# Dense experts turned inside out: blocks outside, experts inside, down weights stationary

### What does this kernel compute?

```python
def _mlp(h, wg, wu, wd):
    return jax.nn.silu(h @ wg) * (h @ wu) @ wd
...
vals, idx = jax.lax.top_k(probs, K)                     # K = 2 of E = 16
vals = vals / (jnp.sum(vals, axis=-1, keepdims=True) + 1e-09)
...                                                     # tokens over capacity get weight 0
expert_outputs = jax.vmap(_mlp)(expert_inputs, w_gate, w_up, w_down)
gathered = expert_outputs[idx_flat, pos_c] * (vals_flat * within)[:, None]
return x + _mlp(x, sw_gate, sw_up, sw_down) + output_tokens.reshape(b, s, d)
```

### Which lines change?

Blocks are outside and experts inside. The down weights are stationary, and `h` moves in 512 columns, so the output comes out as [128 features, 512 tokens] and accumulates over all 17 experts in one PSUM bank. A token's weight now lies along the free axis, so it is applied ahead of the down product: the weights are split into three bf16 parts, transposed, and for each unit one bf16 product with a 0/1 matrix `sel` spreads the expert's row over all partitions, and VectorE multiplies both Silu results by it. Once a block ScalarE copies the output, TensorE transposes it back and VectorE adds it to `x`. All 17 experts' weights are loaded at the start and kept. Each up product and each Silu raises a semaphore of its own, and all loops are unrolled.

```diff
+        wgu, wd0, wd1 = sb("e_gu", [P, N, F0W]), sb("e_da", [P, N, D]), sb("e_db", [F0R, N, D])
+        w_t, sel = sb("e_wt", [PARTS, T], BF16), sb("e_sel", [PARTS, E0, P], BF16)
+        spread_bank, out_bank = ps[:, 6], ps[:, 7]
 ...
-                pe.matmul(o[:, 0], wgu[b][:, 0:P], r, start=True, stop=True)
-                pe.matmul(o[0:64 + F0R, 2], wgu[b][:, 2 * P:F0W], r, start=True, stop=True)
-                pe.matmul(o[:, 1], wgu[b][:, P:2 * P], r, start=True, stop=True).then_inc(up_ready, 1)
+                if k >= 2:
+                    pe.wait_ge(h_ready, k - 1)
+                pe.matmul(o[:, 0], wgu[:, n, 0:P], r, start=True, stop=True).then_inc(up_ready, 1)
+                pe.matmul(o[0:64 + F0R, 2], wgu[:, n, 2 * P:F0W], r, start=True, stop=True).then_inc(up_ready, 1)
+                pe.matmul(o[:, 1], wgu[:, n, P:2 * P], r, start=True, stop=True).then_inc(up_ready, 1)
+            def spread_weight(k):
+                if n > 1:
+                    pe.wait_ge(scaled, 2 * (E0 * b + n - 1))
+                elif b:
+                    pe.wait_ge(added, b)
+                pe.matmul(spread_bank, sel[:, n - 1], w_t[:, b * BLK:(b + 1) * BLK], start=True, stop=True
+                          ).then_inc(spread, 1)
 ...
-                for i in range(TPB):
-                    o = ps[:, 6 + j % 2, i * D:(i + 1) * D]
-                    pe.matmul(o, h0[j % 2][:, i * P:(i + 1) * P], wd0[b][:], start=True, stop=False)
-                    last = pe.matmul(o, h1[j % 2][:, i * P:(i + 1) * P], wd1[b][:], start=False, stop=True)
+                pe.matmul(out_bank, wd0[:, n], h0[k % 2][:], start=(n == 0), stop=False, skip_group_check=True)
+                pe.matmul(out_bank, wd1[:, n], h1[k % 2][:], start=False, stop=(n == N - 1), skip_group_check=True
+                          ).then_inc(down_ready, 1)
+            def turn_out(b):
+                pe.wait_ge(out_taken, b + 1)
+                pe.wait_ge(scaled, 2 * E0 * (b + 1))
+                for j in range(TPB):
+                    last = pe.transpose(spread_bank[:, j * P:(j + 1) * P], out_t[:, j * P:(j + 1) * P], c["ident"][:])
+                last.then_inc(out_turned, 1)
+            up(0)
 ...
+            for k in range(NB * N):
+                if k + 1 < NB * N:
+                    up(k + 1)
+                if k % N == 0 and k:
+                    turn_out(k // N - 1)
+                    down(k)
+                    spread_weight(k + 1)
+                else:
+                    if k + 1 < NB * N:
+                        spread_weight(k + 1)
+                    down(k)
+            turn_out(NB - 1)
 ...
-                act.activation(s0[j % 2][:], o[:, 0], ACT.Silu)
-                act.activation(s1[j % 2][:], o[0:F0R, 2], ACT.Silu).then_inc(silu_done, 1)
+                act.activation(s0[k % 2][:], o[:, 0], ACT.Silu).then_inc(silu_done, 1)
+                act.wait_ge(up_ready, 3 * k + 2)
+                act.activation(s1[k % 2][:], o[0:F0R, 2], ACT.Silu).then_inc(silu_done, 1)
 ...
+            def hidden(k):
+                    dve.wait_ge(spread, m + 1)
+                    dve.tensor_tensor(s0[k % 2][:], spread_bank, s0[k % 2][:], ALU.mult).then_inc(scaled, 1)
+                    dve.wait_ge(silu_done, 2 * k + 2)
+                    dve.tensor_tensor(s1[k % 2][:], spread_bank[0:F0R], s1[k % 2][:], ALU.mult).then_inc(scaled, 1)
+                    dve.wait_ge(scaled, 2 * m + 2)
+                dve.tensor_tensor(h1[k % 2][:], o[64:64 + F0R, 2], s1[k % 2][:], ALU.mult)
+                dve.wait_ge(up_ready, 3 * k + 3)
+                dve.tensor_tensor(h0[k % 2][:], o[:, 1], s0[k % 2][:], ALU.mult).then_inc(h_ready, 1)
 ...
-                for i in range(TPB):
-                    last = dve.scalar_tensor_tensor(out=x[:, m], in0=ps[:, 6 + j % 2, i * D:(i + 1) * D],
-                                                    scalar=weight[:, m, ds(e, 1)], in1=x[:, m],
-                                                    op0=ALU.mult, op1=ALU.add)
+            def add(b):
+                dve.wait_ge(out_turned, b + 1)
+                dve.tensor_tensor(xb, spread_bank, xb, ALU.add).then_inc(added, 1)
```

More of the change, by code:

```diff
@@ L674, in experts0 @@
 def experts0(nc, c, sem, ap, x, hn, hn_t, weight, ps):
-    loaded = [sem("e_loaded0"), sem("e_loaded1")]
-    up_ready, silu_done, h_ready = sem("e_up"), sem("e_silu"), sem("e_h")
-    down_ready, added, prev = sem("e_down"), sem("e_added"), sem("e_init")
+    N, PARTS = E0 + 1, 3 * E0
+    loaded = [sem(f"e_loaded{n}") for n in range(N)]
+    step, split, sel_ready = sem("e_step"), sem("e_split"), sem("e_sel")
+    w_turned, w_taken = sem("e_wturned"), sem("e_wtaken")
+    up_ready, silu_done, h_ready, down_ready = sem("e_up"), sem("e_silu"), sem("e_h"), sem("e_down")
+    spread, scaled = sem("e_spread"), sem("e_scaled")
+    out_taken, out_turned, added, prev = sem("e_outtaken"), sem("e_outturned"), sem("e_added"), sem("e_init")
     with ExitStack() as ctx:
@@ L681, in sb @@
             return ctx.enter_context(nc.sbuf_tensor(name, shape, dt))
-        wgu = [sb(f"e_gu{b}", [P, F0W]) for b in range(2)]
-        wd0 = [sb(f"e_da{b}", [P, D]) for b in range(2)]
-        wd1 = [sb(f"e_db{b}", [F0R, D]) for b in range(2)]
+        wgu, wd0, wd1 = sb("e_gu", [P, N, F0W]), sb("e_da", [P, N, D]), sb("e_db", [F0R, N, D])
+        part, rest, parts = sb("e_part", [P, NT, E0], BF16), sb("e_rest", [P, NT, E0]), sb("e_parts", [P, NT, PARTS])
+        w_t, sel = sb("e_wt", [PARTS, T], BF16), sb("e_sel", [PARTS, E0, P], BF16)
+        pick = sb("e_pick", [PARTS, E0])
         s0 = [sb(f"e_s0{b}", [P, BLK]) for b in range(2)]
@@ L689, in experts0, with expert @@
         h1 = [sb(f"e_h1{b}", [F0R, BLK]) for b in range(2)]
+        out_t = sb("e_out", [P, BLK])
+        spread_bank, out_bank = ps[:, 6], ps[:, 7]
         block = ctx.enter_context(nc.Block())
+        def expert(n):
+            return E0 if n == 0 else n - 1
         @block.sync
         def _(sp):
[L695 to L710, removed]
+            for n in range(N):
+                e = expert(n)
+                sp.dma_start(wgu[:, n], ap["w_gu"][e]).then_inc(loaded[n], 16)
+                sp.dma_start(wd0[:, n], ap["w_d0"][e]).then_inc(loaded[n], 16)
+                sp.dma_start(wd1[:, n], ap["w_d1"][e]).then_inc(loaded[n], 16)
@@ L712, in _ @@
         @block.tensor
         def _(pe):
-            def up(k, b, j):
-                o = ps[:, 3 * (j % 2):3 * (j % 2) + 3]
-                r = hn_t[:, j * BLK:(j + 1) * BLK]
-                pe.matmul(o[:, 0], wgu[b][:, 0:P], r, start=True, stop=True)
-                pe.matmul(o[0:64 + F0R, 2], wgu[b][:, 2 * P:F0W], r, start=True, stop=True)
-                pe.matmul(o[:, 1], wgu[b][:, P:2 * P], r, start=True, stop=True).then_inc(up_ready, 1)
-            def down(k, b, j, early):
-                pe.wait_ge(h_ready, k + 1)
-                if not early:
-                    pe.wait_ge(added, k - 1)
-                for i in range(TPB):
-                    o = ps[:, 6 + j % 2, i * D:(i + 1) * D]
-                    pe.matmul(o, h0[j % 2][:, i * P:(i + 1) * P], wd0[b][:], start=True, stop=False)
-                    last = pe.matmul(o, h1[j % 2][:, i * P:(i + 1) * P], wd1[b][:], start=False, stop=True)
-                last.then_inc(down_ready, 1)
@@ L732, in expert @@
[L732 to L752, removed]
+            def up(k):
+                b, n = k // N, k % N
+                if b == 0:
+                    pe.wait_ge(loaded[n], 48)
+                if k >= 2:
+                    pe.wait_ge(h_ready, k - 1)
+                o, r = ps[:, 3 * (k % 2):3 * (k % 2) + 3], hn_t[:, b * BLK:(b + 1) * BLK]
+                pe.matmul(o[:, 0], wgu[:, n, 0:P], r, start=True, stop=True).then_inc(up_ready, 1)
+                pe.matmul(o[0:64 + F0R, 2], wgu[:, n, 2 * P:F0W], r, start=True, stop=True).then_inc(up_ready, 1)
+                pe.matmul(o[:, 1], wgu[:, n, P:2 * P], r, start=True, stop=True).then_inc(up_ready, 1)
@@ new lines, in spread_weight, with down @@
+            def spread_weight(k):
+                b, n = k // N, k % N
+                if n == 0:
+                    return
+                if n > 1:
[4 more added lines that the diff above has]
+                          ).then_inc(spread, 1)
+            def down(k):
+                b, n = k // N, k % N
+                pe.wait_ge(h_ready, k + 1)
+                if n == 0 and b:
+                    pe.wait_ge(out_taken, b)
+                pe.matmul(out_bank, wd0[:, n], h0[k % 2][:], start=(n == 0), stop=False, skip_group_check=True)
+                pe.matmul(out_bank, wd1[:, n], h1[k % 2][:], start=False, stop=(n == N - 1), skip_group_check=True
+                          ).then_inc(down_ready, 1)
@@ new lines, in turn_out @@
+            def turn_out(b):
[5 more added lines that the diff above has]
+            up(0)
+            pe.wait_ge(split, 1)
+            for r in range(2):
+                if r:
```

(89 more changed lines are left out.)

### What does the profiler show before the change?

The page is one execution under the profiler, slowest core; times in us unless marked ns, Lnnn a source line. Parts: engine busy times, 40 slices in busy tenths (PEclk is TensorE's granted clock), DMA queues, the critical chain, the costliest instruction groups (busy, mean ns, idle before and its releaser), DMA issues. The chain is left out here.

```text
span 3967.2 us, 60083 instructions
## 1 busy us (share of the span) xinstructions
PE 3195.9 (81%) x16418; PEld 1408.7 (36%) x16418; DVE 2813.3 (71%) x7091; ACT 2414.7 (61%) x3503; POOL 1178.1 (30%) x3736
## 2 busy tenths in 40 slices
PE   5899799994577777777777777603999999999879
PEld 3577555553122222222222222101333333333354
DVE  3356444445699999999999999887666666666526
ACT  2256311111799999999999999702555555555420
POOL 0011000003477777777777777500000000000000
PEclk7679899996799999999999999856999999999979
DMA  0000000001540000000000000000000000000000
GB/s 19 6 1 0 7 12 11 11 9 47 69 111 0 1 0 0 0 0 0 0 0 0 0 0 0 1 0 23 19 10 18 9 18 18 9 18 9 5 25 11
DMA packets 24339, 49.62 MB, mean 13 GB/s; under 512 B 6144, under 2 KB 13872, under 8 KB 24080
## 3 DMA queue, kind: packets, MB, share of 16 engines
q1 hardware_dynamic: 24208, 48.24, 5.2%
HBM read 34.20 MB, written 14.02 MB: 12 GB/s over the span
## 5 line engine op out<-in xcount | busy, mean ns | idle before, releaser
L1636 DVE SCALAR_TENSOR_TENSOR b_em<-banks,b_e 128x512 f32<-128x512 f32 x1024 | 651.2, 685 | 333.2 <-ACT b_e L1576 193.9
L1133 DVE MAX8 f_cand<-banks 128x8 f32<-128x256 f32 x2048 | 762.2, 420 | 91.8 <-PE banks L1016 89.0
L1576 ACT ACTIVATE b_e<-banks 128x512 f32<-128x512 f32 x1024 | 536.9, 606 | 452.9 <-PE banks L1490 452.9
L1125 DVE TENSOR_SCALAR_CACHE_REDUCE f_s<-banks 128x2048 f32<-128x2048 f32 x256 | 582.2, 2274 | 35.7 <-PE banks L1016 35.7
L1016 PE MATMUL banks<-f_k,f_q 128*128 (+1 forms) x2048 | 558.5, 420 | 58.3 <-DMA f_k<-parts_k 48.8
L1033 PE MATMUL banks<-f_ones,f_reject 128*128 128x512 bf16 x1024 | 380.4, 387 | 208.1 <-DVE f_cand L1133 200.1
L1074 ACT ACTIVATE f_unused<-f_s,nt 128x2048 bf16<-128x2048 f32 x256 | 508.9, 1988 | 51.8 <-DVE f_s L1125 50.5
L1088 ACT ACTIVATE f_s<-f_s,nt 128x2048 bf16<-128x2048 f32 x256 | 508.8, 1987 | 3.8 <-POOL nt L1267 3.6
L1082 ACT ACTIVATE f_unused<-f_s,f_b1s 128x2048 bf16<-128x2048 f32 x256 | 508.8, 1988 | 3.2 <-POOL f_b1s L1249 3.2
L1514 PE MATMUL banks<-b_em,b_v 128*32 128x512 f32 x2048 | 490.6, 598 | 0.0
L1513 PE MATMUL banks<-b_e,b_v 128*32 128x512 f32 x2048 | 490.6, 598 | 0.0
(11 more groups left out here) (338 smaller groups left out, 4925.3 us busy)
## 6 DMA issues: line engine op xcount, KB each, us to landing
f_q<-parts_q SPq DMA_DIRECT2D x36, 128.0 KB
f_k<-parts_k SPq DMA_DIRECT2D x36, 128.0 KB
stacks_q<-f_q SPq DMA_DIRECT2D x4, 1152.0 KB
stacks_k<-f_k SPq DMA_DIRECT2D x4, 1152.0 KB
b_km<-stacks_k SPq DMA_DIRECT2D x16, 288.0 KB
b_q<-stacks_q SPq DMA_DIRECT2D x16, 288.0 KB
b_kt<-stacks_k SPq DMA_DIRECT2D x16, 288.0 KB
e_gu<-in_w_gu SPq DMA_DIRECT2D x17, 184.0 KB, 2.3
```

The source lines that it names most:

```text
L1125: dve.tensor_scalar(s[t % RING][:], ps[:, 0:NB].rearrange("p a k -> p (a k)"), 1.0, None, ALU.mult, ALU.max, accum_out=mx_all[:, t:t + 1]) ...
L1133: dve.max(cand[t % 2][:, 8 * n:8 * n + 8], ps[:, NB + n // 2, (n % 2) * PART:(n % 2 + 1) * PART]).then_inc(near_read, 1)
L1576: act.activation(e[j % KEPT][:], ps[:, M_BANK[j % BATCH]], ACT.Exp).then_inc(exp_done, 1)
L1636: dve.scalar_tensor_tensor(out=em[j % KEPT][:], in0=ps[:, T_BANK[j % BATCH]], scalar=0.0, in1=e[j % KEPT][:], op0=ALU.is_ge, op1=ALU.mult) ...
```

### How fast was the old version?

| | before |
|---|---|
| runs, us | 3979.61, 3998.22, 3965.8 |
| median, us | 3979.61 |
| profiled execution: its own time, us | 3968.96 |
| profiled execution: span, us | 3967.2 |
| mean granted TensorE clock | 0.899 |
| first load of the stage issued, us | 477.3 |
| first statistics of the next stage, us | 898.35 |

### What was expected?

TensorE was taken to bound the dense experts: 68 shorter units lose 80 to 95 us, a little more at clock 0.97, some 18 us given back, leaving 65 to 90 saved, likeliest 80. Predicted 3900 us, range 3872 to 3930.

### Did it help?

Change in run time: -1.5%.

| | before | after |
|---|---|---|
| median, us | 3974.84 | 3916.69 |
| lowest to highest, us | 3965.8 to 3998.22 | 3914.14 to 3927.03 |
| ratio to before | | 0.985, 95% interval 0.9803 to 0.9897 |
| profiled execution: its own time, span | 3968.96, 3967.2 | 3927.03, 3925.1 |
| stage: first load issued, first statistics behind it | 477.3, 898.3 | 492.4, 859.1 |

A forecast was written before the change was run, and what follows sets the result against it.

The forecast's parts named there:

- a little more: Dense experts: at the granted clock of 0.97, 68 units lose slightly over 80 to 95 us; no size given.
- TensorE bounds the stage: Dense experts: TensorE sets the time, its rows 414.6 of 416.6 us busy, VectorE 170.8 and ScalarE 72.8.
- The unit falls from 5.91 to 4.5 to 4.7 us: One expert on 512 tokens, on TensorE: 5.91 us becomes 4.5 to 4.7; 68 units lose 80 to 95 us.
- 1.7 to 1.8 us: Down products of a unit: four 512-column instructions at 0.43 to 0.45 us each, in place of sixteen taking 3.23 us.
- 0.25: Added bf16 product of 512 columns spreading the expert's weight over partitions: estimated 0.25 us a unit.
- 2.68: Up products of a unit: six f32 instructions taking 2.68 us at full clock.
- The other engines have room: In a unit VectorE takes about 3.1 us with waits and ScalarE 1.2, both under 4.6 us.
- the separate signals are worth nearly nothing: Own signals for each product and activation gain almost nothing, as TensorE has 1.8 us down and 2.6 us up work meanwhile.
- The way to a slower kernel: Spreading, scaling, multiplying and down product in series: PE waits 2 us, unit 6.5 us, about 4035 us; slower given 0.02.
- the opening: Splitting and transposing the weights ahead of the second up product: about 5 us lost beyond the load waited for anyway.
- the turns of the output: Four turns of the output with their additions: 2.5 to 3.5 us lost for each.
- the tail: Longer tail of the experts' stage: 2 us lost.

### Why was the prediction right in its direction and range, and where it missed?

The forecast was 3900 us, in a range of 3872 to 3930; 3916.69 us was measured, against 3974.84 before, ratio 0.985 (0.9803 to 0.9897). The gain was forecast at about 80 us and was 58. The forecast's own terms, 80 to 95 us less 18, give 62 to 77; the likeliest 80 needs more for the clock ("a little more"), which had no size.

**Main cause.** In this stage TensorE is never idle, and it pays for each step between a stationary tile (the operand that is loaded as weights) of 128 rows and one of 48 rows: 0.15 to 0.20 us, and the next weights are not loaded ahead across it. The kernel before makes eight such steps in a unit (one expert on 512 tokens), the changed one four. With nothing changed in the kernel before but the order of every second pair of down products, which also leaves four steps, the unit fell from 5.91 to 5.14 us and the stage from 421 to 358.9; the whole change gave 5.20 and 366.7. Turning sixteen 128-column instructions into four of 512 columns saved nearly nothing beyond that, as they move the same 2,048 columns: with the 48-row operands padded to 128 rows in the kernel before, and no other part of the change, the unit fell from 5.91 to 4.36 us, the stage to 307 us, and the kernel took 3860.88 us, ratio 0.9686 (0.9654 to 0.9717), less than the changed kernel's 0.985. The changed kernel with all its 48-row operands padded took 3879.66 us, ratio 0.973 (0.970 to 0.976). Both ratios are to 3992.30 us, what the kernel before took beside them.

**TensorE bounds the stage: right.** Between 510 and 850 us of the changed kernel's profile it is busy 340.00 of 340.00 us.

**The unit falls from 5.91 to 4.5 to 4.7 us: this step missed.** It measured 5.20. The term at fault is the size of the products: "1.7 to 1.8 us" for the down product measured 2.11 (643.04 to 645.15), "0.25" for the spreading product 0.32, and the up products took 2.77, not 2.68. The reasoning took 0.43 to 0.45 us for a 512-column instruction from up products, which all have 128 rows and stand together, and carried it to products whose neighbours differ in height. Beyond the 0.1 us that the 2.68 already held (three up products at equal height take 2.57), it put the four steps in height at nothing; they cost 0.69 us of the 5.20. With everything at 128 rows the unit was 4.51 us, what the forecast counted. The kernel before already showed the clue, in the attention ahead of this stage, at a granted clock of 1.00 and with 128 rows on both sides (timeline):

```profile
380.31 2.05 PE L457 MATMUL banks<-w_wo,w_yyt 128*128 128x128 f32 x16
382.20 0.38 PE L428 MATMUL banks<-ident,w_p 128*128 128x128 f32 x2
```

Sixteen instructions of the down product's shape in 1.89 us, 0.118 each; the down product paid 0.20 for each of its own (3.23 us for sixteen).

**The other engines have room, and the separate signals are worth nearly nothing: right.** With one signal for three up products and one for two Silu results the kernel took 3924.53 us, ratio 0.9841 (0.9806 to 0.9877), which overlaps the changed kernel's interval; the unit stayed at 5.20 us. The way to a slower kernel, a serial chain of spreading, scaling, multiplying and down product that leaves TensorE waiting 2 us a unit, did not appear: TensorE's load path waited for hidden values seven times in the stage, 4.6 us in all.

**Given back, 18 us for the opening, the turns of the output and the tail: too much.** The opening cost 4.0 us more than before (the second up product starts 12.8 us behind the first load, 8.8 before), close to the 5 that were forecast. The turns of the output, forecast at 10 to 14 us, cost nothing net: from the second up product to the last one, 66 units, the changed kernel took 342.1 us and 66 x 5.20 are 343.2, as the units of the shared expert have no spreading product: at each turn one unit took 4.68 us and the next 5.34. The tail is 11.9 us in both.

**The clock gave about 10 us.** The forecast had called this "a little more". Before, 66 units took 400.4 us where 66 x 5.91 are 390.1: six of them took 7.6 us each. In such a unit the two-instruction up products took 1.53 and 1.71 us, the lower of the two levels, in place of 0.86:

```profile
704.06 1.74 PE L718 MATMUL banks<-hn_t,e_gu 128*128 128x512 f32 x2
705.59 1.91 PE L719 MATMUL banks<-hn_t,e_gu 128*112 128x512 f32 x2
707.30 1.30 PE L720 MATMUL banks<-hn_t,e_gu 128*128 128x512 f32 x2
```

Between 520 and 780 us the granted clock was 0.97 before and, in one profile of each, 1.00 in every kernel with four steps or fewer in a unit, also in the two that keep the short products of the kernel before (one with every second pair swapped, one padded). TensorE's rows are back to back ahead of the drops too. So the drops were seen only with eight steps, and went away with the short instructions kept; how steps lead to a lower clock is left open.

The sum: 66 x 0.71 us are 46.9, the clock 10.3, the turns' balance 1.1, less 4.0 for the opening: 54.3 us, the 421.0 - 366.7 us of the stage in the two profiles. The remaining 4 us of the 58 are not traced. The errors partly offset: the unit's was 33 to 46 us, the turns and the tail, which cost nothing, gave 12 to 16 of it back, and the clock, which had no size in the forecast, 10 more. That is why the range held although the step that carried it was mis-sized; in that it was luck.

### What carries over to other kernels?

Read the cost of a TensorE instruction from start to start, and compare it between places with equal and unequal neighbours: if it is dearer beside a stationary tile of another height, pad the short operand to the full height (zeros in the moving rows), or put products of equal height side by side (48 beside 128 rows is all that was tried here). Do this before rebuilding a loop to have fewer, longer instructions; the same columns cost nearly the same (1.79 and 1.72 us here), and a few lines of padding gained 3.1% where the rebuild gained 1.5%. A change that only alters the order of a sum can move time in a later stage that depends on data, so compare the stage as well as the whole.

### What did the runs show that was not expected?

- A step in height cost 0.17 us (0.69 us over four steps) in the rebuilt kernel and 0.19 us (1.55 us over eight) in the old one, at clock 1.00. It is there with f32 and with bf16 neighbours: taking the two steps at the f32 down product away gained 0.39 us, 0.20 each, the two around the bf16 product 0.30, 0.15 each. A change in columns alone (128 to 112 in the up products) cost nothing: 0.86 us on both sides.
- At equal height a 128x128 f32 weight load is hidden behind a product of only 128 columns: 0.112 us from one instruction to the next, at clock 1.00.
- The projection at the start, equal in all kernels, varied from one execution to the next: the stage of the experts began at 477 to 480 us in six of the eight profiles and at 492.4 and 492.7 us in two (the changed kernel and the one with only its down product padded). In the six, some of the projection's products took 592 ns, in the two none took less than 1057. From about 40 us on, seven steps of the projection took 1.75 us each in the profile of before and 3.41 in that of the changed kernel, and its next batch began at 58.93 and 73.40 us. The granted clock does not tell the two apart: from 35 to 50 us it reads 0.87 before and 1.00 after, and why the products were slower is open. It moves a single time by some 15 us, a quarter of the effect under study, and is most of why the two profiled executions differ by 41.9 us where their stages differ by 54.3.
- One batch of the data-dependent ranking is worth 48.4 us, 1.2% of the kernel.
